# Where the node layer's statistics are taken, and what the message stage computes, in a graph network kernel

### What does this kernel compute?

```python
def _mlp(h, W, b, gamma, beta):
    h = relu(h @ W + b)
    return gamma * (h - mean(h, 0)) * rsqrt(var(h, 0) + EPS) + beta

node_feat = _mlp(x, W_node, ...)              # statistics over all nodes
edge_feat = _mlp(edge_attr, W_edge, ...)      # statistics over all edges
message = concatenate([x[src], x[dst], edge_feat], 1)
message = _mlp(message, W_msg, ...)
x = layernorm(x + segment_sum(message, dst, n) + node_feat)
# then two graph convolutions with W1 and W2, a PReLU after each, and
x = layernorm(x + h)
```

### What does the change do?

The pass over the edges now also loads x in columns, computes the node layer and takes its statistics, and stores the relu of the edge layer to a table in DRAM, `feat_tab`. The message stage no longer computes either layer: it reads `feat_tab` into the slots of `xc`, and takes the edge part from there. The columns of source and target rows have two sets of buffers, and both are now copied by ScalarE (the target's was copied by VectorE). TensorE does a half's window sums before the products of the half ahead of it, not after. LEAD is 14. SyncE reads the first edge ends of a half with one multi-value load. The buffers of the weights and some of the statistics moved.

```diff
-LEAD = 7
+LEAD = 14
...
+    feat_tab = nc.dram_tensor("feat", [2 * groups, C, COLS], F32, kind="Internal").ap()
...
-            g_far = sb1("g_far", [P, HALF, C])
-            g_cols = sb1("g_cols", [C, 2, COLS])
-            feat = sb1("feat", [C + 1, COLS])
-            ea = sb1("ea", [P, 2, COLS])
-            xc = sb1("xc", [C + 1, 2, COLS])
-            h = sb1("h", [C, COLS])
-            h4 = [h[:], feat[0:C, :], g_cols[:, 0, :], g_cols[:, 1, :]]
-            st = sb1("st", [C, 2 * groups, 6])
+            g_far = g_dst[:].rearrange("p s u c -> p (s u) c")
+            g_cols = sb1("g_cols", [C, 2, 2, COLS])
+            ea = sb1("ea", [P, COLS])
+            xc = sb1("xc", [C + 1, SLOTS, COLS])
+            h4 = [g_cols[:, i // 2, i % 2, :] for i in range(SLOTS)]
+            st_e = sb1("st_e", [C, 2 * groups, 6])
...
+            h_node = [x_win[:, i].rearrange("p u w c -> p (u w c)")[:, 0:COLS] for i in range(2)]
...
-            ps_t, ps_d, ps_e, ps_n, ps_p, ps_s = bank[0], bank[1], bank[2:4], bank[4], bank[5:7], bank[7]
+            ps_t, ps_d, ps_n, ps_p, ps_s = bank[0], bank[1], bank[0:2], bank[5:7], bank[7]
...
                     dve.wait_ge(e_relu[s], it + 1)
-                    V.bn_stats(st[:, bass.ds(it * (2 * SLOTS) + s, 1), :].rearrange("p a k -> p (a k)"),
+                    V.bn_stats(st_e[:, bass.ds(it * (2 * SLOTS) + s, 1), :].rearrange("p a k -> p (a k)"),
                                h4[s % SLOTS]).then_inc(e_stat[s], 1)
+                    dve.wait_ge(n_relu[s], it + 1)
+                    V.bn_stats(st_n[:, bass.ds(it * (2 * SLOTS) + s, 1), :].rearrange("p a k -> p (a k)"),
+                               h_node[s % 2]).then_inc(n_stat[s], 1)
...
-                def node_stats(b, i):
-                    dve.wait_ge(n_relu[i % 2], nth_of(b, i))
-                    V.bn_stats(st[:, bass.ds(b * IN_BLOCK + i, 1), :].rearrange("p a k -> p (a k)"), h[:]).then_inc(n_stat[i % 2], 1)
-
-                def columns(b, i):
-                    dve.wait_ge(d_sum[i % 2], nth_of(b, i))
-                    V.tensor_copy(g_cols[:, 1, :], ps_d[0:C, :]).then_inc(dst_cols[i % 2], 1)
...
+                def features_out(s, it):
+                    half = it * (2 * SLOTS) + s
+                    if not peeled(it):
+                        half = sp.snap(half)
+                    sp.wait_ge(e_relu[s], it + 1)
+                    if not peeled(it):
+                        sp.sem_inc(sp_passed, 1)
+                    sp.dma_start(feat_tab[bass.ds(half, 1), :, :].rearrange("o c e -> (o c) e"), h4[s % SLOTS]).then_inc(e_out[s], 16)
+
+                def layers_in(s, it):
                     at = it * (2 * SLOTS * COLS) + s * COLS
                     if not peeled(it):
                         at = sp.snap(at)
-                    if later(it):
-                        sp.wait_ge(ea_used[s], it)
                     k = 32 * (s % SLOTS)
-                    sp.dma_start(ea[k:k + 5, s // SLOTS, :], a["eaT"][:, bass.ds(at, COLS)]).then_inc(ea_in[s], 16)
+                    if later(it) or s >= SLOTS:
+                        four = before(s, it, SLOTS)
+                        sp.wait_ge(ea_used[four[0]], four[1] + 1)
+                        if not peeled(it):
+                            sp.sem_inc(sp_passed, 1)
+                    sp.dma_start(ea[k:k + 5, :], a["eaT"][:, bass.ds(at, COLS)]).then_inc(ea_in[s], 16)
+                    if later(it) or s >= SLOTS:
+                        sp.wait_ge(n_layer[four[0]], four[1] + 1)
+                        if not peeled(it):
+                            sp.sem_inc(sp_passed, 1)
+                    sp.dma_start(xc[0:C, s % SLOTS, :], a["xT"][0:C, bass.ds(at, COLS)]).then_inc(xc_in[s], 16)
+                    if later(it) or s >= 3:
+                        features_out(*before(s, it, 3))
                     if peeled(it) and it == 0 and s == 2 * SLOTS - 1:
                         for to, of in loads:
                             sp.dma_start(to, of).then_inc(nodes_in, 16)
-                prepass(sp, edge_stats)
+                prepass(sp, layers_in)
...
-                    lows = [sp.value_load(ends_i[0:1, 1, bass.ds(it * (SLOTS * HALF) + s * HALF + u, 1)], min_val=0, max_val=n_pad - 1)
-                            for u in range(near(s), HALF)]
+                        more = sp.snap(more)
+                    half = it * SLOTS + s
+                    if not peeled(it):
+                        half = sp.snap(half)
+                    lows = values_of_row(nc, ends_i[0:1, 1, bass.ds(it * (SLOTS * HALF) + s * HALF, HALF)], n_pad - 1)[near(s):]
                     if there(last_one):
                         sp.wait_ge(hot_x_set[1 - q], hots_until(last_one))
                     sp.dma_start(dst_i[:, skip:], a["dst_row"][:, bass.ds(more, COLS - skip)].to_broadcast([XP, COLS - skip])).then_inc(dst_in[q], 16)
-                    if q == 0:
-                        edge_features(ago(s, it, -2))
-                    if there(two):
-                        sp.wait_ge(n_layer[q], nth(two))
+                    if later(it):
+                        sp.wait_ge(pre[q], nth((s, it - 1)))
                         if not peeled(it):
                             sp.sem_inc(sp_passed, 1)
-                    sp.dma_start(xc[0:C, q, :], a["xT"][0:C, bass.ds(at, COLS)]).then_inc(xc_in[q], 16)
+                    sp.dma_start(xc[0:C, s, :], feat_tab[bass.ds(half, 1), :, :].rearrange("o c e -> (o c) e")).then_inc(feat_in[s], 16)
...
-                    T.matmul(ps_pre[s % SLOTS][0:C, :], w_edge[k:k + 5, :], ea[k:k + 5, s // SLOTS, :], start=True, stop=True).then_inc(ea_used[s], 1)
+                    T.matmul(ps_pre[s % SLOTS][0:C, :], w_edge[k:k + 5, :], ea[k:k + 5, :], start=True, stop=True).then_inc(ea_used[s], 1)
+                    pe.wait_ge(xc_in[s], it * 16 + 16)
+                    if peeled(it) and it == 0 and s == 0:
+                        pe.wait_ge(iotas, 4)
+                    if later(it) or s >= 2:
+                        two = before(s, it, 2)
+                        pe.wait_ge(n_relu[two[0]], two[1] + 1)
+                    T.matmul(ps_n[s % 2][0:C, :], w_node[:], xc[:, s % SLOTS, :], start=True, stop=True).then_inc(n_layer[s], 1)
...
-                        T.matmul(o, g_cols[:, 0, e], w_src[:], start=True, stop=False)
-                        T.matmul(o, g_cols[:, 1, e], w_dst[:], start=False, stop=False)
-                        last = T.matmul(o, feat[:, e], w_ef[:], start=False, stop=True)
+                        T.matmul(o, g_cols[:, q, 0, e], w_src, start=True, stop=False)
+                        T.matmul(o, g_cols[:, q, 1, e], w_dst, start=False, stop=False)
+                        last = T.matmul(o, xc[:, s, e], w_ef[:], start=False, stop=True)
...
-                            for k in range(2 * SLOTS):
-                                pe.wait_ge(e_relu[k], in_all(k))
-                        if q == 0:
-                            for k in range(2):
-                                pe.wait_ge(mea_in[s + k], it * 16 + 16)
-                            if not first:
-                                pe.wait_ge(feat_set[1], nth(last_one))
-                            for k in range(2):
-                                T.matmul(ps_e[k][0:C, :], w_edge[32 * (s + k):32 * (s + k) + 5, :], ea[32 * (s + k):32 * (s + k) + 5, 0, :],
-                                         start=True, stop=True).then_inc(e_layer[k], 1)
-                    if there(last_one):
-                        products(last_one)
...
-                        pe.wait_ge(xc_in[q], nth(here) * 16)
-                        if first:
-                            pe.wait_ge(nodes_in, 16 * len(loads))
-                        else:
-                            pe.wait_ge(n_relu[1 - q], nth(last_one))
-                        T.matmul(ps_n[0:C, :], w_node[:], xc[:, q, :], start=True, stop=True).then_inc(n_layer[q], 1)
+                    if there(last_one):
+                        products(last_one)
...
+                        act.wait_ge(e_out[other], it * 16 + s // SLOTS * 16)
                     nc.scalar.activation(h4[s % SLOTS], ps_pre[s % SLOTS][0:C, :], ACT.Relu).then_inc(e_relu[s], 1)
+                    act.wait_ge(n_layer[s], it + 1)
+                    if later(it) or s >= 2:
+                        two = before(s, it, 2)
+                        act.wait_ge(n_stat[two[0]], two[1] + 1)
+                    nc.scalar.activation(h_node[s % 2], ps_n[s % 2][0:C, :], ACT.Relu).then_inc(n_relu[s], 1)
...
-                    if there(last_one):
-                        message(last_one)
                     if there(here):
                         act.wait_ge(turned[q], nth(here))
                         if first:
-                            act.wait_ge(steps, when["e_stats"])
-                        nc.scalar.copy(g_cols[:, 0, :], ps_t[0:C, :]).then_inc(src_cols[q], 1)
-                        act.wait_ge(e_layer[q], nth(here))
```

(113 more changed lines are left out.)

### What did one profiled run look like?

The page is one execution under the profiler, slowest core; times in us unless marked ns, Lnnn a source line. Parts: engine busy times, 40 slices in busy tenths (PEclk is TensorE's granted clock), DMA queues, the critical chain, the costliest instruction groups (busy, mean ns, idle before and its releaser), DMA issues. The chain is left out here.

```text
span 2288.9 us, 52728 instructions
## 1 busy us (share of the span) xinstructions
PE 1976.7 (86%) x14240; PEld 1725.3 (75%) x14240; DVE 1593.9 (70%) x6424; ACT 910.2 (40%) x2552; POOL 1365.2 (60%) x1485
## 2 busy tenths in 40 slices
PE   8799999999999299999993878887875799999997
PEld 4477887877778277777772877877775799998897
DVE  8734666656566799999994555656654577777766
ACT  6422333323333066666663112111211355555555
POOL 6676777767620033333335777777773777777772
PEclk9978999999999599999996899899997899999999
DMA  2345776767654167777774777777774789899996
GB/s 63 98 118 141 173 165 157 163 151 166 146 140 122 48 200 205 205 204 205 204 205 107 168 180 180 179 180 178 177 180 103 187 217 222 216 222 217 219 217 149
DMA packets 567279, 387.81 MB, mean 169 GB/s; under 512 B 365041, under 2 KB 512649, under 8 KB 567006
## 3 DMA queue, kind: packets, MB, share of 16 engines
q1 hardware_dynamic: 356908, 224.37, 38.4%
q0 software_dynamic: 53440, 101.51, 19.3%
q10 hardware_dynamic: 156658, 58.70, 9.8%
HBM read 248.79 MB, written 135.55 MB: 168 GB/s over the span
## 5 line engine op out<-in xcount | busy, mean ns | idle before, releaser
L1185 POOL DMA_INDIRECT l_g_rows<-z,ends_i x784 | 746.1, 952 | 276.6 <-issue 238.5
L1264 DVE TENSOR_SCALAR l_hot<-iota_i,l_win 96x128 f32<-96x128 int32 x1568 | 334.1, 299 | 324.7 <-DMA l_win<-rows 318.4
L1351 PE MATMUL bank<-ident,z_res 128*96 128x128 f32 x1568 | 332.5, 295 | 174.2 <-DVE l_hot L1264 173.3
L585 POOL DMA_INDIRECT msg<-in_x,ends_i x392 | 371.7, 948 | 125.1 <-issue 119.2
L1351 PEld LDWEIGHTS bank<-ident,z_res 128*96 128x96 f32 x1568 | 225.8, 175 | 196.8 <-DVE l_hot L1264 144.9
L1352 PE MATMUL bank<-l_hot,l_win 97*96 97x128 f32 x1568 | 320.2, 287 | 0.0
L1353 PE MATMUL bank<-l_hot,l_win 96*96 96x128 f32 x1568 | 320.1, 287 | 0.0
L949 POOL DMA_DIRECT2D x<-l_x_rows x98 | 73.6, 751 | 371.0 <-ACT l_x_rows L1116 371.0
L1406 ACT ACTIVATE z_res<-bank,dinv 128x96 f32<-128x96 f32 x392 | 101.3, 341 | 424.7 <-PE bank L1362 406.3
L1352 PEld LDWEIGHTS bank<-l_hot,l_win 97*96 97x96 f32 x1568 | 232.2, 176 | 0.0
L1353 PEld LDWEIGHTS bank<-l_hot,l_win 96*96 96x96 f32 x1568 | 230.9, 175 | 0.0
(11 more groups left out here) (213 smaller groups left out, 4070.1 us busy)
## 6 DMA issues: line engine op xcount, KB each, us to landing
l_win<-rows SPq DMA_DIRECT2D x1176, 73.5 KB, 2.0
rows<-l_g_rows SPq DMA_DIRECT2D x196, 192.0 KB, 3.3
x_win<-in_x SPq DMA_DIRECT2D x294, 72.0 KB
rows<-msg ACTq DMA_DIRECT2D x49, 392.0 KB
xc<-in_xT SPq DMA_DIRECT2D x98, 192.0 KB
l_xc<-in_xT SPq DMA_DIRECT2D x98, 192.0 KB, 2.8
x<-l_x_rows POOLq DMA_DIRECT2D x98, 192.0 KB, 3.0
z<-z_res POOLq DMA_DIRECT2D x98, 192.0 KB, 3.5
```

The source lines that it names most:

```text
L585: nc.gpsimd.indirect_dma_start(msg[:, c, 0:C], None, a["x"], bass.IndirectOffsetOnAxis(ends_i[:, 0, c:c + 1], axis=0)).then_inc(gathered[g ...
L1185: nc.gpsimd.indirect_dma_start(g_rows[:, h % GS, u, :], None, z_of, bass.IndirectOffsetOnAxis(ends_i[:, 0, c:c + 1], axis=0)).then_inc(gat ...
L1264: V.tensor_scalar(hot[0:XP, h % 2, u * XW + w, :], iota_i[0:XP, :], float((h * HALF + u) * P), win[0:XP, s, u, w, DST:DST + 1], ALU.add, A ...
L1351: T.matmul(to, z_res[:, h * HALF + u, :], ident[:], start=True, stop=False)
```

### How fast was the old version?

| | |
|---|---|
| three runs | 2280.04, 2313.55, 2347.55 us (median 2313.55) |
| the profiled execution | 2290.82 us, its span 2288.9 us |
| busy, share of the span | TensorE 86%, weight loads 75%, VectorE 70%, GpSimd 60%, ScalarE 40% |
| DMA | 387.81 MB, 169 GB/s over the span |

### Did it help?

The kernel now needs 12.9% more time.

| | before | after |
|---|---|---|
| runs | 2274.62 to 2347.55 us, median 2296.8 (4) | 2563.36 to 2583.1 us, median 2568.65 (4) |
| profiled execution | 2290.82 us, span 2288.9 us | 2583.1 us, span 2580.4 us |

The ratio of after to before is 1.129, 95% interval 1.123 to 1.136: 13% slower, where 1.3% was forecast (2343 us against the 2313.55 known then). Two runs of the kernel before (2313.55 and 2347.55 us) fell in a slower state of the chip, and the ratio is of fast runs alone; the medians give 1.118. The profiled execution of the kernel after is the slowest of its four, 14 us above their median.

A forecast was written before the change was run, and what follows sets the result against it. GpSimd was taken to pace the message stage as closely as TensorE. Start at 197 us, tables 14, gathers 427, last pairs 140 end it near 778, 34 later, some 3 regained: 2343 us, range 2298 to 2400.

The forecast's parts named there:

- The pass over the edges: Before the message stage: the longer pass takes 1.85 us a half, 180 us in all, 110 us more than before.
- The direction: Whole kernel: slower, at 2343 us; chances 0.35 slower by over 2%, 0.58 within 2%, 0.07 faster by over 2%.
- GpSimd's gathers: Message stage: after about 14 us for the tables, 342 gathers at 1.25 us take 427 us; 12.5 us a pair.
- The last 14 pairs: End of message stage: 14 pairs gathered ahead, 10 us each, 140 us, limited by edge-end loads alternating with comparisons.
- The sum: Message stage: begins at about 197 us, ends near 778 us, 34 us later than before; some 3 us come back behind.
- The way out that was named: Rival: pass at 1.4 us a half, GpSimd never stalling, final pairs at 9.2 us, kernel 2295 us; no separate chance given.

### Why was the prediction wrong?

The forecast was 2343 us, slower by a little over 1%; measured were 2568.65 us. The direction held, the size didn't, and the range ended 169 us below. The pass over the edges grew from 71 to 382 us, 311 us more where 110 were forecast; the message stage, which gave two layers away, got 30 us shorter.

**The pass over the edges (the term that failed).** The forecast gave it 1.85 us a half, from a node matmul at 1.0 us of TensorE, as it costs in the message stage. That left 0.85 us for the edge matmul, whose overlap it rightly said would end. It took 3.9 us: 382 us instead of 180, and this error of 200 us is most of the miss. In the pass TensorE runs at 1.2 GHz and not at 2.4, and every matmul of 512 columns takes 1.95 us there, the five-row edge matmuls too, since a node matmul between them ends their overlap. That is the main cause of the slowdown, and it was shown: with the edge matmul replaced in place by one of 97 rows, the clock was high, a matmul started every 0.86 us, the pass took 185 us (1.9 us a half, near what was forecast), and the kernel 2390 us instead of 2569. With the edge matmuls put back to back in fours it took 2396 us, with all its work. Both kernels keep every load and store of the pass, so these were not what set 3.9 us; without the store of the edge layer alone the kernel still took 2571 us.

The low clock and the lost overlap cost this much only together. At a granted clock of 0.50, four edge matmuls back to back took 2.04 us and a node matmul among node matmuls 1.80 us. From these a half with edges in fours is estimated at 2.3 us even if the clock never rises; at the high clock, without overlap, it took 1.9 us.

The trace of before held the warning. The edge matmul's records there last 1094 ns, while the node matmul's of as many columns last 610 ns in the message stage. The forecast read the short spacing of 0.72 us a half, which four concurrent matmuls give, and took the price of one from another stage. In the kernel before, the low clock cost the pass little: at 0.51 us a half, measured at the low clock with the edges in fours, TensorE had less to do than VectorE, whose statistics take 0.68 us a half and which was busy for 53 of 58 us.

The Trainium skill, page "TensorE: Matmul & The Clock Gate", section "What's actually happening", says that the low clock is the default state and that TensorE's activity releases it. The trace agrees for the message stage (granted clock 0.83 with TensorE busy for 90 of 100 us, 0.98 with it busy for 100 of 100 in the kernel that had two buffers for its edge ends), and disagrees for the pass if activity is read as busy time: busy for 360 of 360 us and at 1.95 us a matmul to the end. Section "Seeing it yourself" of that page of the Trainium skill warns that the clock's trace events can be unreliable. The granted clock of 1.00 printed over this pass fits that; whether events are missing or the view prints 1.00 until the first one is not shown. The Trainium skill, same page, "Part 3: Packing small matmuls — row/col tiling", gives 3.07 times for four row groups at once. In the kernel with the edges in fours, four edge matmuls took 1.04 us at the high clock; one after another they would take an estimated 3.4 us, from the 0.86 us of a 97-row matmul, which makes 3.3 times.

**GpSimd's gathers (right).** The forecast had GpSimd idle until the message stage's tables, about 14 us into it, and then gathering for 427 us. The tables' gathers began at 414.3 us, some 14 us after the stage began at about 400 us, and the last source gather started at 841.2 us, 427 us later. Between the two times lie the 342 gathers of the forecast. GpSimd sets the pace there at 12.5 us a pair as forecast, so the 76 us per 47 halves taken off TensorE gave nothing for those pairs.

**The last 14 pairs (too few and too short).** Forecast: 14 pairs at 10 us, 140 us. Measured: 190 us from the last gather to the last product, for 16 pairs at 11.9 us. The two extra pairs are 20 us of the miss, the slower pace 30 us. The forecast named the load of the edge ends that alternates with the comparisons, but gave a pair of it 10 us; one pair, measured, is 11.7 us (4.9 and 3.2 us from issue to comparison, 1.1 and 2.1 us of comparisons), with the granted clock at 1.00. With two buffers for those edge ends a pair took 9.3 us, the stage ended 50 us earlier, the kernel took 2530 us, and TensorE was busy for 100 of 100 us where it had been for 90.

**The sum.** Pass 202 us more than forecast, last pairs 50 us more, together 252 us; the last product was forecast at about 778 us and started at 1031.5 us. (Against the 742 us of before, 778 is 36 us later and not the 34 of the forecast; nothing hangs on it.) The way out that was named, a pass of 1.4 us a half, was not reached in any run: even at the high clock it took 1.9 us, with DMA busy for 0.85 of its time.

**What stays open.** Why five-row matmuls between others leave the clock low was not measured, only that they do: the matmul put in their place had 97 rows, but also the weights and array rows of its neighbour. Splitting all matmuls into four of 128 columns (2575 us) did not raise the clock. With the edge matmuls in fours it was high for part of the pass. With no edge matmul at all it was mostly low (0.60 on average, TensorE busy for 143 of 170 us). Nor is it shown why a matmul in the mixed pass takes 1.95 us, when node matmuls in a row take 1.80 us at the same clock.

### What carries over to other kernels?

Price a moved matmul by the clock of the stretch that it moves to: compare the duration of one record there with that of a matmul of as many columns elsewhere, and don't read the price off the spacing where matmuls overlap. Here small-row matmuls lost their overlap when others were put between them (1.95 us each instead of 0.51), and the clock stayed low; keep them back to back. Work taken off an engine shortens a stage only as far as the next pace allows, here GpSimd's gathers at 12.5 us a pair, and behind them a load into a single buffer.

### What did the runs show of the hardware that was not expected?

A TensorE that is busy without a gap can stay at its lower clock: 360 us of five-row and 97-row matmuls in turn, 1.95 us each. The same number of matmuls of the same columns, all with 97 rows and the same weights, ran at 0.86 us each, and the kernel was 179 us faster with more arithmetic. And the granted clock read 1.00 over the slow stretch and 0.99 over the fast one: only the durations told them apart.
